# Gated linear attention beside an FFN: one 80-column product per chunk and head in place of two products of 32 and 48 columns

**Profiler page.** The page is one execution under the profiler, slowest core; times in us unless marked ns, Lnnn a source line. Parts: engine busy times, 40 slices in busy tenths (PEclk is TensorE's granted clock), DMA queues, the critical chain, the costliest instruction groups (busy, mean ns, idle before and its releaser), DMA issues.

```text
span 677.8 us, 27427 instructions
## 1 busy us (share of the span) xinstructions
PE 599.7 (88%) x12622; PEld 326.4 (48%) x12680; DVE 474.3 (70%) x804; ACT 231.8 (34%) x324; POOL 188.7 (28%) x150
## 2 busy tenths in 40 slices
PE   0899898998989979889889899879989987999987
PEld 0445443444445446445545555545545553555543
DVE  5787896799998884795888782796794569670121
ACT  4843533535332523323402334320323331133450
POOL 1125453161111112215331132440222423122253
PEclk9899998999899989989999999999999997999999
DMA  9563354501113150112503200511210010100021
GB/s 269 198 219 144 132 210 158 185 31 63 34 63 127 63 190 7 62 66 80 174 4 117 75 4 32 166 60 65 66 66 4 23 45 2 66 4 4 4 62 63
DMA packets 33315, 57.72 MB, mean 85 GB/s; under 512 B 4784, under 2 KB 13104, under 8 KB 32176
## 3 DMA queue, kind: packets, MB, share of 16 engines
q1 hardware_dynamic: 29792, 55.65, 23.9%
q10 hardware_dynamic: 3408, 0.32, 0.4%
HBM read 37.08 MB, written 18.87 MB: 83 GB/s over the span
## 4 chain that ended last, share of the span: by engine, by line
PE 60%; DVE 26%; issue 6%; POOL 3%; ACT 2%; DMA 1%; DVEq 0%; SPq 0%; POOLq 0%; ACTq 0%
PE two L965 14%; PE acc L979 14%; PE gla L1013 14%; PE gla L1078 5%; PE acc L991 5%; PE two L1078 4%; DVE Qd L721 2%; DVE Kd L722 2%; DVE qm L852 2%; DVE qblk L829 2%; DVE st L656 2%; DVE A L789 1%; DVE qm L844 1%; PE acc L1013 1%; DVE nat L667 1%
## 5 line engine op out<-in xcount | busy, mean ns | idle before, releaser
L491 POOL TENSOR_TENSOR hh<-hid,hh 128x512 f16<-128x512 f32 x64 | 76.6, 1196 | 303.7 <-ACT hh L627 303.7
L965 PE MATMUL two<-X,wup 128*128 128x512 f16 x512 | 122.8, 384 | 0.4 <-issue 0.4
L979 PE MATMUL acc<-wdn,hh 128*128 128x512 bf16 x454 | 110.0, 383 | 10.0 <-issue 9.3
L627 ACT ACTIVATE hh<-hid 128x512 f16<-128x512 f32 x64 | 40.3, 630 | 172.2 <-PE acc L979 172.1
L1078 PE MATMUL gla<-X,wT 128*128 128x512 f16 x384 | 93.2, 396 | 3.8 <-DVE set L682 3.8
L1078 PE MATMUL two<-X,wT 128*128 128x512 f16 x384 | 89.0, 385 | 2.3 <-ACT X L508 2.3
L620 ACT ACTIVATE hid<-two,bup 128x512 f32<-128x512 f32 x64 | 44.0, 687 | 113.5 <-PE two L965 113.5
L979 PEld LDWEIGHTS acc<-wdn,hh 128*128 128x128 f16 x512 | 46.0, 98 | 51.4 <-issue 3.0
L965 PEld LDWEIGHTS two<-X,wup 128*128 128x128 bf16 x512 | 45.8, 98 | 50.3 <-issue 1.8
L464 POOL TENSOR_TENSOR hid<-ynT,qblk 128x1024 f32<-128x1024 f32 x16 | 31.2, 1950 | 134.3 <-DVE qblk L834 134.3
L1078 PEld LDWEIGHTS gla<-X,wT 128*128 128x128 f16 x384 | 37.7, 101 | 48.8 <-issue 6.1
(11 more groups left out here) (143 smaller groups left out, 933.6 us busy)
## 6 DMA issues: line engine op xcount, KB each, us to landing
qkav_far<-set SPq DMA_DIRECT2D x8, 1024.0 KB, 6.1
wT<-qkav_far SPq DMA_DIRECT2D x8, 1024.0 KB, 6.7
nat<-in_L_attn_x_dram SPq DMA_DIRECT2D x8, 512.0 KB, 5.5
ynT<-in_L_ffn_up_kernel_dram SPq DMA_DIRECT2D x8, 512.0 KB, 4.0
ynT<-n_L_ffn_down_kernel_dram SPq DMA_DIRECT2D x8, 512.0 KB, 3.8
set<-qkav_far SPq DMA_DIRECT2D x4, 1024.0 KB, 5.8
nat<-in_L_attn_x_dram SPq DMA_DIRECT2D x16, 256.0 KB, 2.9
out_dram<-nat SPq DMA_DIRECT2D x16, 256.0 KB, 2.4
```

What stands on the lines that cost most here:

```text
L491: nc.gpsimd.tensor_tensor(hh[:, n % 2, 1, :], hid[:, n % 2, :], hh[:, n % 2, 0, :], ALU.subtract).then_inc(h_lo, 1)
L627: nc.scalar.activation(hh[:, n % 2, 0, :], hid[:, n % 2, :], ACT.Copy).then_inc(h_hi, 1)
L965: last = nc.tensor.matmul(two[f % 2][:], wup[:, t, f * P:(f + 1) * P], X[g % 2][:, b, t, :], start=(t == 0 and b == 0), stop=(t == DT - 1 ...
L979: last = nc.tensor.matmul(acc[j][:], hh[:, f % 2, b, j * P:(j + 1) * P], wdn[:, f, :], start=(f == 0 and b == 0), stop=(f == FT - 1 and b ...
```

**Timings so far.**

| | before |
|---|---|
| time, median of 3 runs | 677.85 us (675.71 to 680.38) |
| the profiled execution, its own time | 679.58 us |
| its span in the profile | 677.8 us |
| mean granted TensorE clock, as a share of full speed | 0.977 |
| busy: TensorE (PE) | 599.7 us, 88% |
| busy: VectorE (DVE) | 474.3 us, 70% |
| busy: ScalarE (ACT) | 231.8 us, 34% |
| busy: GpSimd (POOL) | 188.7 us, 28% |
| chain that ended last | PE 60%, DVE 26%, issue 6% |
| first FFN product of the main stage | at about 233 us |

**Reference program.**

```python
xn = layernorm(x)                       # x: 2 x 1024 x 512, 16 heads of 32
q, k, v = xn @ Wq.T * 32**-0.5, xn @ Wk.T, xn @ Wv.T
g = log_sigmoid(xn @ Wg.T)
S = S * exp(g_t)[..., None] + k_t[..., None] * v_t[..., None, :]   # scan over time, per head
y_t = einsum('bhk,bhkv->bhv', q_t, S)
attn = layernorm(y, gamma, beta) @ Wo.T
# FFN with weights rounded to 4-bit codes in blocks of 32, hidden size 2048
ffn = gelu(xn @ w_up + b_up) @ w_dn + b_dn
out = x + attn + ffn
```

**Patch.**

`Ad` and `Al` become one piece `A`. The same keys serve all of its 80 columns: `Kd`, the keys scaled to the middle of their block of 8. The 48 level columns of the queries are therefore multiplied by the missing rest of the block's gates (`rest8`, `block01`), and the separate key tile `Kl` is gone. A constant factor of 2^28 is moved from the keys to the queries. A PSUM bank holds six chunks of 80 columns, so a head tile is done in three units of 6, 5 and 5 chunks (48 pieces of products in all, where there were 16 in two parts each and 32), and the result is copied out by four masked copies for each unit. The list of pieces is ordered anew: the outputs of one half of a group stand between the weights of the next group's halves, VectorE's steps stand one by one between the weight units, at most one weight unit follows each FFN step, and the budget is 1.08 in place of 1.17. In the first stage, the second half of the first group is prepared up to its level columns before the main stage begins, and the states of the first half are moved behind it. Changed indices of semaphores and places of buffers are left out below.

```diff
-PARTS = {"Ad": 2, "Al": 1, "U": 2, "Y": 4}
-FIRST_RATE, RATE = 1.5, 1.17
-FIRST_GAP, STATES_GAP, NORM_GAP = 1, 4, 4
+PARTS = {"A": 1, "U": 2, "Y": 4}
+UNITS = [(0, 6), (6, 11), (11, 16)]
+FIRST_RATE, RATE = 1.5, 1.08
+FIRST_GAP, NORM_GAP = 2, 4
...
     def pieces(kind, g, hf):
-        n = 4 if kind == "Al" else 2
+        n = 6 if kind == "A" else 2
         return [(kind, g, i, p) for i in range(n * hf, n * hf + n) for p in range(PARTS[kind])]
 
-    queue = [("I", 0, 1, 0), ("R1", 0, 1, 0), ("gap", FIRST_GAP, 0, 0)] + pieces("Y", 0, 0)
+    def weights(g, hf, *then):
+        a = pieces("A", g, hf)
+        work = [("D", *then, p) for p in range(3)] if then else []
+        if hf == 0 or g == 0:
+            work = [("R2", g, hf, 0)] + [("R3", g, hf, p) for p in range(3)] + work
+        for n, step in enumerate(work):
+            a.insert(2 * n + 1, step)
+        return a
+
+    queue = [("gap", FIRST_GAP, 0, 0)]
     for g in range(G):
         more = g + 1 < G
-        levels = pieces("Al", g, 1)
-        queue += pieces("Ad", g, 1) + levels[:1] + [("R2", g, 1, 0)] + levels[1:2] + [("R3", g, 1, 0)] + levels[2:]
-        queue.append(("S", g, 0, 0) if g else ("D", 1, 0, 0))
-        queue += pieces("U", g, 1) + [("S", g, 1, 0)]
-        queue += [("D", g + 1, 0, 0)] if more and g else []
+        queue += weights(g, 1, g + 1, 0) if more else weights(g, 1)
+        queue += [("S", g, 0, 0)]
+        queue += pieces("U", g, 1)
         queue += [("I", g + 1, 0, 0), ("R1", g + 1, 0, 0)] if more else []
-        queue += pieces("Y", g, 0) if g else [("gap", STATES_GAP, 0, 0)]
+        queue += [("S", g, 1, 0)]
+        queue += pieces("Y", g, 0)
+        if more:
+            queue += weights(g + 1, 0, g + 1, 1) + [("I", g + 1, 1, 0), ("R1", g + 1, 1, 0), ("R2", g + 1, 1, 0)]
         queue += pieces("Y", g, 1)
         queue += [("carry", g, 0, 0), ("carry", g, 1, 0)] if more else []
         queue += [("yT", g, j, 0) for j in range(NT)] + [("LN", g, 0, 0)]
-        if more:
-            levels = pieces("Al", g + 1, 0)
-            queue += pieces("Ad", g + 1, 0) + levels[:1] + [("R2", g + 1, 0, 0)]
-            queue += levels[1:2] + [("R3", g + 1, 0, 0)] + levels[2:3] + [("D", g + 1, 1, 0)] + levels[3:] + [("I", g + 1, 1, 0), ("R1", g + 1, 1, 0)] + pieces("U", g + 1, 0)
+        queue += pieces("U", g + 1, 0) + [("R3", g + 1, 1, p) for p in range(3)] if more else []
     items, later, due, hold, closed, todo, rate = [], {3: [("qb", 0, 14, 0)], 5: [("qb", 0, 15, 0)]}, [], 0, True, 0, FIRST_RATE
     for tick, unit in enumerate(large):
         items.append(unit)
@@ -114,8 +122,8 @@
         due += later.pop(tick, [])
         items += [item for item in due if item[0] == "lo"]
...
-        todo = min(todo, 1) + rate
-        while due and closed or queue and (todo >= 1 or queue[0][0] not in PARTS and queue[0][0] != "yT") and tick >= hold:
+        todo, taken = min(todo, 1) + rate, 0
+        while due and closed or queue and not (taken and queue[0][0] == "A") and (todo >= 1 or queue[0][0] not in PARTS and queue[0][0] != "yT") and tick >= hold:
...
-EARLY = [(kind, 0, i) for kind, n in (("Ad", 2), ("Al", 4), ("U", 2)) for i in range(n)]
-BANK_TURN = [item[:3] for item in MAIN if item[0] in ("Ad", "Al", "U", "Y", "yT", "hT", "qb") and item[3] == 0]
+EARLY = [(kind, 0, i) for kind, n in (("A", 6), ("U", 2)) for i in range(n)]
+BANK_TURN = [item[:3] for item in MAIN if item[0] in ("A", "U", "Y", "yT", "hT", "qb") and item[3] == 0]
...
+COLS = C + LEVEL_COLS
+SHIFT = 2.0 ** 28
...
         suf = sb("suf", [P, 2 * TG], F32)
-        Qd = sb("Qd", [P, 2, TG], F32)
         Kd = sb("Kd", [P, 2, TG], F32)
-        levels = sb("levels", [P, 2 * TG + 2 * NCH * LEVEL_COLS], F32)
-        Kl = levels[:, 0:2 * TG].rearrange("p (a n) -> p a n", a=2)
-        Ql = levels[:, 2 * TG:].rearrange("p (a n) -> p a n", a=2)
+        Qa = sb("Qa", [P, 2 * NCH, COLS], F32)
+        Qd = Qa[:, :, 0:C]
+        Ql = Qa[:, :, C:COLS].rearrange("p c (h w) -> p c h w", h=2)
+        rest8 = sb("rest8", [P, 8 * NCH, 1], F32)
         block1 = sb("block1", [P, 2 * NCH, 1], F32)
-        wo_stage = levels[:, 0:DT * D].rearrange("p (t d) -> p t d", t=DT)
-        msk_stage = levels[:, DT * D:DT * D + MASK_COLS]
+        block01 = sb("block01", [P, 2 * NCH, 1], F32)
...
-                        sp.wait_ge(up_mm, 4 * dt - 1)
+                        sp.wait_ge(up_mm, 2 * dt + 1)
...
-                        sp.wait_ge(up_mm, FT * (g + 1) + 2 * dt)
+                        sp.wait_ge(up_mm, FT * (g + 1) + 2 * dt - 3)
...
-                    pool.wait_ge(wo_lo, 1)
-                    nc.gpsimd.memset(levels[:, 0:2 * TG], 0.0).then_inc(zeros, 1)
...
                 if g or hf:
-                    dve.wait_ge(a_d, 4 * g + 2 * hf)
+                    dve.wait_ge(a_mm, 12 * g + 6 * hf)
+                else:
+                    dve.wait_ge(wo_lo, 1)
...
+                chain.mark(nc.vector.tensor_copy(rest8[:], p[:, :, 7:8]))
...
+            def rest_of(b, n):
+
+                return rest8[:].rearrange("p (c b) o -> p c (b o)", b=C // 8)[:, :, b:b + 1].to_broadcast([P, 2 * NCH, n])
+
             def levels_of_8(g, hf):
 
-                if g or hf:
-                    dve.wait_ge(a_l, 8 * g + 4 * hf)
+                pre, q = sets[g % 2][:, 0], sets[g % 2][:, 2]
+                p16, q16 = (of(t, hf).rearrange("p (c h w) -> p c h w", h=2, w=16) for t in (pre, q))
+                chain.mark(nc.vector.tensor_tensor(Ql[:, :, :, 0:8], q16[:, :, :, 8:16], p16[:, :, :, 8:16], ALU.mult))
+                link(nc.vector.tensor_copy(block1[:], blocks(of(pre, hf), C)[:, :, 15:16]))
+                rest02 = rest8[:].rearrange("p (c h b) o -> p c h (b o)", h=2, b=2)[:, :, :, 0:1]
+                chain.mark(nc.vector.tensor_tensor(Ql[:, :, :, 0:8], Ql[:, :, :, 0:8], rest02.to_broadcast([P, 2 * NCH, 2, 8]),
+                                                   ALU.mult))
+                chain.mark(nc.vector.tensor_tensor(block01[:], block1[:], rest_of(0, 1), ALU.mult))
+
+            def levels_of_16(g, hf):
+
+                pre, q = sets[g % 2][:, 0], sets[g % 2][:, 2]
+                link(nc.vector.tensor_tensor(Ql[:, :, 1, 8:24], blocks(of(q, hf), C)[:, :, 16:32], blocks(of(pre, hf), C)[:, :, 16:32],
+                                             ALU.mult))
+                link(nc.vector.tensor_tensor(Ql[:, :, 0, 8:24], Ql[:, :, 1, 8:24], block01[:].to_broadcast([P, 2 * NCH, 16]),
+                                             ALU.mult))
+                nc.vector.tensor_tensor(Ql[:, :, 1, 8:24], Ql[:, :, 1, 8:24], rest_of(1, 16), ALU.mult).then_inc(qk_l, 1)
+
+            def whole_chunk(g, hf, part):
+
                 pre, k, q = sets[g % 2][:, 0], sets[g % 2][:, 1], sets[g % 2][:, 2]
-                kl = blocks(Kl.rearrange("p a n -> p (a n)"), C)
-                ql = Ql.rearrange("p a (c h w) -> p (a c) h w", h=2, w=24)
-                p16, q16 = (of(t, hf).rearrange("p (c h w) -> p c h w", h=2, w=16) for t in (pre, q))
-                chain.mark(nc.vector.tensor_tensor(kl[:, :, 0:24], blocks(of(k, hf), C)[:, :, 0:24], blocks(suf[:], C)[:, :, 0:24],
-                                                   ALU.mult))
-                chain.mark(nc.vector.tensor_tensor(ql[:, :, :, 0:8], q16[:, :, :, 8:16], p16[:, :, :, 8:16], ALU.mult))
-                link(nc.vector.tensor_copy(block1[:], blocks(of(pre, hf), C)[:, :, 15:16]))
-
-            def levels_of_16(g, hf):
-
-                pre, q = sets[g % 2][:, 0], sets[g % 2][:, 2]
-                ql = Ql.rearrange("p a (c h w) -> p (a c) h w", h=2, w=24)
-                link(nc.vector.tensor_tensor(ql[:, :, 1, 8:24], blocks(of(q, hf), C)[:, :, 16:32], blocks(of(pre, hf), C)[:, :, 16:32],
-                                             ALU.mult))
-                nc.vector.tensor_tensor(ql[:, :, 0, 8:24], ql[:, :, 1, 8:24], block1[:].to_broadcast([P, 2 * NCH, 16]),
-                                        ALU.mult).then_inc(qk_l, 1)
-
...
-            def weights_out_in_block(g, dt):
-
-                wait_apart(dve, (a_d, 4 * g + dt + 1))
-                nc.vector.copy_predicated(A[:, dt, :, :], msk[:, 0:32].unsqueeze(1).to_broadcast([P, NCH, C]),
-                                          bank_of("Ad", g, dt)[:].rearrange("p (c t) -> p c t", t=C)).then_inc(a_d_out, 1)
-
-            def weights_out_levels(g, i):
-
-                dt, chunks = i // 2, slice(i % 2 * (NCH // 2), (i % 2 + 1) * (NCH // 2))
-                wait_apart(dve, (a_l, 8 * g + i + 1), (a_d_out, 4 * g + dt + 1))
-                src = bank_of("Al", g, i)[:, 0:NCH // 2 * LEVEL_COLS].rearrange("p (c w) -> p c w", w=LEVEL_COLS)
-
-                def move(t, w, n):
+            def weights_out(g, i):
+
+                dt, (lo, hi) = i // 3, UNITS[i % 3]
+                n = hi - lo
+                wait_apart(dve, (a_mm, 12 * g + i + 1))
+                src = bank_of("A", g, i)[:, 0:n * COLS].rearrange("p (c w) -> p c w", w=COLS)
+
```

(174 more changed lines are left out.)

30 lines of the change are left out of this document (13 added, 17 removed).

**Predicted.** The prediction took TensorE to hold the time from the end of the projections on, and summed 677.85 - 16 (merging) - 7 (waits for `Kd`) + 2 (new waits) = 657 us, 8 times in 10 between 645 and 674.

**Effect.** The edit cost 1.2% of the run time.

The changed kernel takes 687.18 us (686.5 to 687.97, 4 runs) against 679.12 us for the kernel before in the same comparison: ratio 1.0119, 95% interval 1.0064 to 1.0175. It is slower, by 1.2%; 657 us had been forecast.

The account below looks back on a forecast made before the run.

Parts of the forecast that it names:

- the merging: On TensorE, products of 32 and 48 columns become one of 80: 31 ns x 512 = 16 us less, nearly all on the path.
- 2 us for new waits: First weights of the main stage need the second half's levels, finished only shortly after the projections: 2 us more.
- issue gaps that it left out: TensorE's 20.7 us of issue gaps before the small products, of which the prediction counted nothing as saved.
- the rival: Theory B of the experiments: VectorE's larger work, 300 us busy in the main stage against 283, is the cost; no chance given.
- VectorE has the room, so little of that should reach the end: VectorE's added copies (at most 29 us) and multiplications (some 4 us) fit its room in the middle stretches.
- The wait that the prediction did name: At the main stage's start, the first weights wait for the second half's levels; 2 us put down for new waits.
- the waits for `Kd`: TensorE's three waits for the scaled keys, 7.1 us, should go, as the second half's keys are prepared well ahead.
- The slower case that was named: VectorE returns banks late, 0.7 us at each of about 44 later weight units, 31 us: 686 us; slower by over 1%: 0.12.

**Why the prediction was wrong.**

The prediction took TensorE as the engine that sets the time, counted 16 us off its work for the merging and 7 us off its waits, added 2 us for new waits, and gave 657 us (645 to 674). The measured time is 687.18 us, 1.2% above the kernel before (679.12 us in the same comparison).

**Main cause.** TensorE does less work in the changed kernel, but in the new order it stops for longer at single points, and behind most of these stops it works at half clock for some us. The balance of the main stage, from the two traces:

| | us |
|---|---|
| waits for other engines: 10.7 before, 24.8 after | +14.1 |
| gaps put down to issue: 32.8 before, 23.0 after | -9.8 |
| half clock while TensorE had products: about 12.5 us before, about 29 after, each costing half of it | +8.3 |
| work at full clock (busy 396.65 and 398.23 us, less the line above) | -6.7 |
| main stage: 444.6 before, 450.6 after | +6.0 |

The busy part of the half-clock time was counted stretch by stretch and is good to a few us; the sum is bound by the busy and idle times. The forecast for this stage was -21 us (-16, -7, +2), so it was off by 27: 19.1 in the waits, where it had -5, 8.3 in the half clock and 9.3 in the work, less the 9.8 us of issue gaps that it left out.

The test is in two edits of order that leave all work in place. With VectorE's whole-chunk steps (two multiplications and a transposition of a group's second half) moved from behind the normalisation to between the next weights, the kernel took 678.78 us, 0.9958 of the kernel before; with the transposes of the normalised rows one FFN step later as well, 674.34 us, 0.9883 of it. In that last kernel the waits for GpSimd's low halves (GpSimd subtracts VectorE's 16-bit cast from the normalised rows, and TensorE transposes both) are 3.2 us in place of 14.5, and the half-clock time is 22.4 us in place of 38.4. Its main stage is 438.4 us, 12.2 less than in the changed kernel: 8.8 less of waits for other engines, some 6 less by half clock, 2.8 more of issue gaps. So the loss lay in where the steps stand, not in the merged product or in VectorE's larger work, which was the rival (302 us busy in the main stage of that faster kernel, 300 in the changed kernel, 283 before).

**Failed step: "VectorE has the room, so little of that should reach the end", 2 us for new waits.** The step read VectorE's share of busy time in long stretches. What counted was the order in its queue, and the waits for other engines, those for `Kd` aside, grew by 21 us. The preparation of the next half (reciprocals, scalings, level columns), some 17 us in one piece, stands ahead of the statistics of the rows, and the whole-chunk steps stand right behind the normalisation, where they slow GpSimd: one low half took 4.21 us where VectorE's multiplications with two SBUF inputs followed its casts, 1.94 us beside the casts alone and 1.15 us undisturbed. The transposes behind them waited 14.5 us, where they had waited 3.0 us before. They waited 8.6 us with the whole-chunk steps moved away, and 3.0 us with the preparation moved behind the normalisation too. The wait that the prediction did name, for the second half's levels at the start of the main stage, took 5.2 us alone.

**Left out of the sum: the clock.** The prediction priced a stop by its length. In the trace a stop of 4.8 us from 340 us on is followed by a stretch from 345 to 350 us with a mean granted clock of 0.57, in which TensorE is busy 4.67 us of 5. The changed kernel has six such falls in its main stage, 38 us at the lower clock; the kernel before has three, 14 us. The length of a stop alone does not decide it: in the changed kernel the clock fell behind one of 2.3 us at 453 us and stayed full behind two of 2.8 and 2.9 us.

**Mis-sized: the merging, 16 us.** The direction was right, the size was off by more than two. The step drew a line through 32 and 48 columns (47.5 and 55.6 ns for four records) and read 72 ns at 80 columns. Measured were 91 ns: 40.9 us for the main stage's merged products where the two kinds took 46.2 us, 5.3 us less. The line missed two things. A piece costs about 0.2 us at its ends whatever its length (at full clock 64 and 128 records of 32 columns took 0.75 and 1.29 us, those of 48 columns 0.88 and 1.57, and 40 and 48 merged ones 0.89 and 1.03), and the merged pieces are shorter (40 or 48 records against 64 or more), so each record bears more of it. And four further records took about 34 ns at 32 columns, 43 at 48 and 70 at 80, which is some 0.6 ns per added column up to 48 and 0.8 beyond. Some 3 of the 91 ns are half clock. With the products issued as 32 and 48 columns again and nothing else changed, the kernel took 694.04 us, 5 to 7 us more than merged, which agrees with the size, though TensorE was at half clock for 13 us less there.

**Right: the waits for `Kd` (the scaled keys), 7.1 us, are gone.** But a merged unit needs the level columns as well as the in-block ones before it can begin, where the in-block products used to run while the levels were still being made. With VectorE's preparation moved behind the normalisation, TensorE waited 14.5, 12.8 and 8.6 us for the last level column at three places, and the kernel took 712.39 us. The order cannot be chosen freely once the products are merged.

**The slower case that was named** (VectorE returns PSUM banks late, 0.7 us for each of 44 units, 686 us) met the time but not the mechanism: waits put down to the masked copies came to 0.6 us, issue gaps before the merged pieces to 0.7 us, and VectorE's main-stage work grew by 18 us, not by over 30. That the time agreed is luck; the stops were few and long.

What stays open: with the first weight unit one step later beside the moved whole-chunk steps, the kernel took 684.66 us, slower than with the moved steps alone, by waits for the combination (8.2 us), the states (3.4 us) and the low halves (12.1 us). Why that list meets the other engines worse was not settled. Nor was the wait of about 5 us for the level columns at the start of the main stage removed in any run.

**What to carry to other kernels.**

Where one in-order list feeds several engines, read room from what stands ahead of each needed step in its engine's queue, not from the engine's busy share; here moving a 3.7 us block of VectorE's took 8 us off the time, and moving a 17 us block as well put 34 us on. Price a stop of TensorE by its length and the half clock that can follow it: a few stops of 3 to 5 us cost more here than dozens of gaps below 1 us, which the change did reduce. A product of two merged into one starts only when the later of the two operands is ready, so the operand's whole preparation moves onto the start of the first piece.

**What the runs showed of the hardware beyond expectation.**

GpSimd's subtraction on 128x512 took 1.15 us alone, 1.94 us beside VectorE's casts and up to 4.21 us where VectorE's multiplications with two inputs in SBUF followed them. An engine busy for 29% of the span so caused the largest sum of TensorE's waits, 14.5 us in six stops.

TensorE also stopped inside pieces that had already begun, with nothing in the list but "issue". In the changed kernel a `Y` piece stands still from 273.97 us on:

```profile
278.48 0.21 PE L1039 MATMUL gla<-set,S 32*32 32x32 f32 x1 [4.51 <-issue]
```

From 273.7 to 278.6 us the DMA engines moved 1.04 MB of a reload, and the queues show one packet of the instruction queue in it:

```profile
q1 hardware_dynamic: 521, 1.04, 61.7%
q8 instruction: 1, 0.02, 1.2%
```

Two such stops of the kernel before (2.36 us at 241 and 2.43 us at 295 us) fall into a reload with one instruction packet too; its third, of 1.60 us at 496 us, has no DMA traffic beside it. That TensorE waited for its instructions behind the reload is possible for the first three, but no run took the reload away, and with 84 such packets in the span of 684.7 us, one in about 8 us, a single packet within a stop of 5 us is weak evidence. The cause stays open.
